# A two-stage image kernel: x loaded in smaller first pieces, chunks normalised one ahead, edge copies moved behind the taps

**Profiler page.** How to read it: one execution, slowest core, us unless ns; L and a number is a source line. 1 busy time by engine, 2 the same in 40 slices (tenths; PEclk the granted TensorE clock), 3 DMA queues, 4 the chain that set the end, 5 groups by cost and what they waited for, 6 DMA issues and landing times.

```text
span 811.4 us, 16901 instructions
## 1 busy us (share of the span) xinstructions
PE 705.3 (87%) x5791; PEld 381.7 (47%) x5791; DVE 650.5 (80%) x1033; ACT 463.8 (57%) x701; POOL 221.4 (27%) x158
## 2 busy tenths in 40 slices
PE   5769997398989999999999999999999679999900
PEld 4546775267753444444444444444444346565500
DVE  6897998979978777777777777777776768888898
ACT  5444553144448666666666666666666457878800
POOL 0000000000001443444334433443344500069700
PEclk9879998799999999999999999999999969999965
DMA  9757553355642222222222223222322161029985
GB/s 381 300 193 250 163 155 97 93 160 164 182 136 78 79 79 94 89 78 78 84 99 78 78 81 101 79 78 83 99 79 65 40 240 46 0 103 358 342 358 210
DMA packets 42691, 112.68 MB, mean 139 GB/s; under 512 B 6696, under 2 KB 6824, under 8 KB 41736
## 3 DMA queue, kind: packets, MB, share of 16 engines
q1 hardware_dynamic: 42632, 111.82, 40.9%
HBM read 71.86 MB, written 33.55 MB: 130 GB/s over the span
## 4 chain that ended last, share of the span: by engine, by line
PE 70%; DVE 19%; issue 3%; ACT 3%; DMA 3%; SPq 1%; DVEq 0%; ACTq 0%
PE bank_h L1215 15%; PE bank_o L1240 14%; PE bank_h L1284 10%; PE bank_w L1233 8%; PE bank_h L1131 8%; PE bank_t L1226 4%; DVE field L756 4%; PE bank_y L1203 3%; PE bank_t L1195 3%; DVE arena L738 2%; PE bank_h L1144 2%; DVE arena L338 2%; DVE field L338 2%; DMA field<-in_xa 1%; PE bank_o L1154 1%
## 5 line engine op out<-in xcount | busy, mean ns | idle before, releaser
L525 POOL TENSOR_TENSOR t_r<-t_var,half 128x8 f32<-128x8 f32 x64 | 104.7, 1636 | 469.3 <-DVE t_var L919 469.3
L637 ACT ACTIVATE arena<-bank_h,b_all 128x1024 f32<-128x1024 f32 x128 | 135.6, 1121 | 0.0
L1215 PE MATMUL bank_h<-y_t,w_c 64*64 64x512 f32 x1024 | 124.8, 602 | 0.8 <-ACT arena L637 0.8
L1240 PE MATMUL bank_o<-arena,w_s 128*64 128x512 f32 x512 | 124.0, 605 | 0.3 <-ACT arena L637 0.3
L1131 PE MATMUL bank_h<-field,arena 64*64 64x256 f32 x1536 | 97.4, 392 | 22.0 <-issue 18.2
L653 ACT ACTIVATE arena<-bank_t 128x512 f32<-128x512 f32 x64 | 38.3, 598 | 134.7 <-DVE t_sum L939 134.6
L970 DVE SCALAR_TENSOR_TENSOR arena<-bank_o,cols,arena 128x512 f32<-128x512 f32 x64 | 48.0, 751 | 81.7 <-PE bank_o L1240 81.6
L1003 DVE SCALAR_TENSOR_TENSOR bank_h<-field,bn,bank_h 128x256 f32<-128x256 f32 (+1 forms) x228 | 94.8, 463 | 16.6 <-PE bank_h L1284 14.3
L582 ACT ACTIVATE field<-bank_h 128x512 f32<-128x512 f32 (+1 forms) x64 | 38.3, 598 | 102.7 <-PE bank_h L1144 102.3
L1131 PEld LDWEIGHTS bank_h<-field,arena 64*64 64x64 f32 x1536 | 64.8, 139 | 47.7 <-issue 27.1
L667 ACT ACTIVATE field<-bank_w 128x512 f32 (+1 forms) x64 | 73.1, 1142 | 12.4 <-DVE bn_parts L975 12.4
(11 more groups left out here) (153 smaller groups left out, 1034.6 us busy)
## 6 DMA issues: line engine op xcount, KB each, us to landing
arena<-in_x_blocks SPq DMA_DIRECT2D x64, 256.0 KB, 2.8
t_dram<-arena SPq DMA_DIRECT2D x64, 256.0 KB, 2.9
arena<-in_taps SPq DMA_DIRECT2D x48, 320.0 KB, 4.9
field<-in_xa SPq DMA_DIRECT2D x7, 2080.0 KB, 15.1
arena<-t_dram SPq DMA_DIRECT2D x24, 512.0 KB, 6.1
out<-arena SPq DMA_DIRECT2D x24, 512.0 KB, 4.2
tap_last<-in_taps SPq DMA_DIRECT2D x16, 320.0 KB, 4.6
field<-t_dram SPq DMA_DIRECT2D x8, 512.0 KB, 7.5
```

What stands on the lines that cost most here:

```text
L525: pool.tensor_tensor(r, t_var[:, (k - 5) % 4, :], half[:], ALU.pow).then_inc(pool_step, 1)
L637: nc.scalar.activation(hidden[:, kk % 2, q, :], bank_h[q][:], ACT.Gelu_apprx_tanh, bias=b1_all[:, q:q + 1]).then_inc(gelu_done, 1)
L1215: last = pe.matmul(bank_h[q][op, g * BLOCK:(g + 1) * BLOCK], w1_c[gp, q * P + o * C:q * P + (o + 1) * C], y_t[gp, kk, :], start=True, stop ...
L1240: last = pe.matmul(bank_o[g * C:(g + 1) * C, :], w2_s[:, q, :], hidden[:, kk, q, g * BLOCK:(g + 1) * BLOCK], start=(q == 0), stop=(q == 1))
```

**Old kernel.**

| what | value |
|---|---|
| median of 3 runs | 813.37 us (812.17 to 814.62) |
| profiled execution, its own time | 813.33 us |
| span of the profile | 811.4 us |
| TensorE busy | 705.3 us (87%) |
| VectorE busy | 650.5 us (80%) |
| ScalarE busy | 463.8 us (57%) |
| GpSimd busy | 221.4 us (27%) |
| mean granted TensorE clock | 0.949 of full speed |

**Task.**

```python
x = x + conv_ref(_ln_c(x), ...)      # channel layernorm; 7x7 depthwise conv; layernorm over
                                     # channels; 64 -> 256 gelu -> 64; scaled by ls
t = _to_tokens(x)
t = t + ffn_ref(_ln_t(t), ...)       # W, batch norm over all tokens, then a scan
                                     # y = sigmoid(Wx_t + y @ V.T) over the image tokens
x = _from_tokens(t, x)

def _ln_c(v, eps=1e-06):
    m = jnp.mean(v, axis=1, keepdims=True)
    s = jnp.var(v, axis=1, keepdims=True)
    return (v - m) / jnp.sqrt(s + eps)
```

**Change tried.** The first quarter of x is loaded in four transfers with a semaphore each. The presets of the edge buffers move from VectorE to GpSimd. ScalarE calls a square root on a scrap column ahead of each of the first two real ones. The first chunk is scaled by its natural half, then its swapped half in two parts. From the first conv sum on, VectorE normalises one chunk further ahead; conv sum 6 of the first image pair moves ahead of the second pair's mean; chunk 9 is centred while the reciprocal is swapped. TensorE runs pairs 28 and 29 ahead of the second pair's squares. The edge copies of chunk 8 are issued after pair 31's step, behind the taps of pairs 32 to 35. The scaled y gets a place of its own and the first two blocks are scaled and the first turned before the last chunk of the convolution; conv sum 6 of the second pair is done in two halves.

```diff
+            for k in range(LOAD // PIECE):
+                sp.dma_start(field[:, k * PIECE * CELL:(k + 1) * PIECE * CELL],
+                             xa[0, :, k * PIECE * CELL:(k + 1) * PIECE * CELL]).then_inc(x_first[k], 16)
+            for c in range(LOAD, C, LOAD):
                 load_x(0, c, LOAD)
...
-                if pair % NATURAL == NATURAL - 1 and pair // NATURAL + 2 < NP * GROUPS:
-                    load_edges(pair // NATURAL + 2)
+                if pair % NATURAL == NATURAL - 1:
+                    chunk = pair // NATURAL + 2
+                    if chunk == GROUPS + 1:
+                        load_edges(GROUPS)
+                    if chunk != GROUPS and chunk < NP * GROUPS:
+                        load_edges(chunk)
...
+            pool.memset(edges[0][:], 1.0)
+            pool.memset(edges[1][:], 1.0).then_inc(edges_set, 1)
...
+            nc.scalar.activation(act_scrap[:], ident[:, 0:1], ACT.Sqrt)
             act.wait_ge(mean_turned, 1)
...
-            for g in range(GROUPS):
+            for g in range(GROUPS - 1):
                 keep_conv(0, g, g % 2)
...
-                if g == GROUPS - 2:
-                    root(1, sum2[:, 0])
+            act.wait_ge(conv_summed, GROUPS - 2)
+            keep_pairs(0, GROUPS - 1, 1, 0, CONV_RING)
+            nc.scalar.activation(act_scrap[:], ident[:, 0:1], ACT.Sqrt)
+            root(1, sum2[:, 0])
+            keep_pairs(0, GROUPS - 1, 1, CONV_RING, NATURAL)
...
-            keep_pairs(1, GROUPS - 1, 1, 0, CONV_RING)
             keep_y(0, 0)
-            keep_pairs(1, GROUPS - 1, 1, CONV_RING, NATURAL)
+            keep_pairs(1, GROUPS - 1, 1, 0, NATURAL)
...
+            def scale_first(from_channel, start, end, r):
+
+                at = cells(0, from_channel + start, from_channel + end)
+                return dve.tensor_tensor(at, at, r.unsqueeze(1).to_broadcast([P, end - start, SPAN]), ALU.mult)
+
             dve.wait_ge(x_r_ready, 1)
+            scale_first(0, 0, NATURAL, sum2[:, 0])
             dve.wait_ge(x_r_kept, 1)
-            norm_part(0, 0, ALU.mult, sum2, 0, 2)
-            norm_part(0, 0, ALU.mult, sum2, 2, NATURAL)
+            scale_first(NATURAL, 0, 2, sum2[:, 1]).then_inc(normed1, 2)
+            scale_first(NATURAL, 2, NATURAL, sum2[:, 1]).then_inc(normed1, 2)
...
-                norm_x(0, g + 3)
+                if g == 0:
+                    norm_x(0, 3)
+                if g < 4:
+                    norm_x(0, g + 4)
...
+            sum_conv(0, 6)
             dve.wait_ge(mean_turned, 2)
...
-            sum_conv(0, 6)
+            norm_part(1, 1, ALU.subtract, sum1, 0, NATURAL)
...
             norm_part(1, 0, ALU.mult, sum2, 0, NATURAL)
-            norm_x(1, 1)
+            norm_part(1, 1, ALU.mult, sum2, 0, NATURAL)
...
-            for g in range(5, GROUPS - 1):
-                sum_conv(1, g)
+            sum_conv(1, 5)
...
             for n in range(AHEAD):
                 scale_y(n, n)
+            sum_conv(1, GROUPS - 2, 0, 2)
+            sum_conv(1, GROUPS - 2, 2, FOLD)
             sum_conv(1, GROUPS - 1, 0, CONV_RING)
...
-            conv(2, 28)
+            conv(2, 30)
             add_squares(1)
             turn_mean(1)
-            conv(28, PAIRS)
+            conv(30, PAIRS)
...
             turn_y(0, 0)
-            conv(ALL_PAIRS - CONV_RING, ALL_PAIRS)
+            conv(ALL_PAIRS - NATURAL, ALL_PAIRS)
```

More of the change, by code:

```diff
@@ L154, in build @@
         hidden = arena[:, 8 * BLOCK:16 * BLOCK].rearrange("p (k q n) -> p k q n", k=2, q=2)
-        y_scaled = arena[:, square2_at:square2_at + 2 * BLOCK].rearrange("p (k n) -> p k n", k=2)
         t_norm = arena[:, square2_at + 4 * BLOCK:square2_at + 6 * BLOCK].rearrange("p (k n) -> p k n", k=2)
@@ L215, in build @@
         w1_g, wt_8 = raw_cols(HID), raw_cols(H)
-        t_square = arena[:, raw_from:raw_from + BLOCK]
+        y_scaled = arena[:, raw_from:raw_from + 2 * BLOCK].rearrange("p (k n) -> p k n", k=2)
+        t_square = arena[:, square2_at:square2_at + BLOCK]
         bank_y = pb("bank_y", 512)
@@ L229, in build @@
         pre = [bank_h[s // 2][:, (s % 2) * 512:(s % 2) * 512 + ROWS_COLS] for s in range(STREAMS)]
+        x_first = [sem(f"x_first{k}") for k in range(LOAD // PIECE)]
         x_in = [sem(f"x_in{k}") for k in range(NP * LOADS)]
@@ L351, in load_x @@
                              xa[m, :, at:at + channels * CELL]).then_inc(x_in[LOADS * m + start // LOAD], 16)
-            for c in range(0, C, LOAD):
+            for k in range(LOAD // PIECE):
+                sp.dma_start(field[:, k * PIECE * CELL:(k + 1) * PIECE * CELL],
+                             xa[0, :, k * PIECE * CELL:(k + 1) * PIECE * CELL]).then_inc(x_first[k], 16)
+            for c in range(LOAD, C, LOAD):
                 load_x(0, c, LOAD)
@@ L562, in square_x @@
                 q = m * LOADS + piece * PIECE // LOAD
-                act.wait_ge(x_in[q], X_LOADED[q])
+                if m == 0 and piece < LOAD // PIECE:
+                    act.wait_ge(x_first[piece], 16)
+                else:
+                    act.wait_ge(x_in[q], X_LOADED[q])
                 if square_free[m, piece]:
@@ L722, in _ @@
             link(last)
-            dve.memset(edges[0][:], 1.0)
-            dve.memset(edges[1][:], 1.0).then_inc(edges_set, 1)
             dve.wait_ge(consts, 1)
@@ L1089, in _ @@
             pe.wait_ge(swap_set, 1)
-            pe.wait_ge(x_in[0], 16)
-            add_x(0, LOAD)
+            for k in range(LOAD // PIECE):
+                pe.wait_ge(x_first[k], 16)
+                add_x(k * PIECE, (k + 1) * PIECE)
             pe.wait_ge(x_in[1], 16)
@@ L1189, in _ @@
             last.then_inc(setup_pe, 1)
-            conv(34, ALL_PAIRS - CONV_RING)
+            conv(34, ALL_PAIRS - NATURAL)
             def turn_t(tile):
```

**After the run.** New time over old: 0.9933, so faster.

The changed kernel took 806.45 us (median of 7 runs, 804.15 to 809.46), beside 812.62 us for the kernel before (7 runs, 810.94 to 814.62): a ratio of 0.9933, 95% interval 0.9916 to 0.9950. That is 5.4 us less, between 4.1 and 6.8. The forecast was 805.0 us in a range of 802.0 to 810.0.

A forecast was written before the change was run, and what follows sets the result against it. Three resources were taken to bound in turn: x's loads and VectorE (head), TensorE (taps), VectorE with SyncE's queue (seam and behind). Gains 5.7 + 2.0 + 0.7 = 8.4 us gave 805.0 us, range 802.0 to 810.0.

The forecast's parts named there:

- the seam: Between the two image pairs: chunk 8 scaled about 2.4 us earlier, taps ahead of edge copies, pair 32 ending about 5.7 us sooner.
- the end of the convolution: TensorE's 1.57 us idle for the first scaled y and part of the 0.63 us turn go: 2.0 us.
- the head: Start of the kernel: earlier square root table load and natural half scaled during the swap, 0.7 us in all, allowing for overlap.
- loading the first quarter of x in four pieces: In the head: brings nothing, since VectorE's sums wait for the second quarter, landed at 13.38 us.
- calling a square root early: In the head: the 1.28 us table load goes, but VectorE's subtraction beside it hides half: 0.6 us.
- scaling the natural half of the first chunk first: In the head: scaling it while the other half is swapped saves about 0.6 us more before the first edges.
- The strongest case against: At the seam: copies land no sooner than taps did, second pair's squares held up, VectorE 5 us late; 817 us; slower 0.03.

**Why the prediction was right, and which term was too large.**

The forecast was 8.4 us less, in three terms: 5.7 at the seam between the image pairs, 2.0 at the end of the convolution, 0.7 in the head. The kernel became 5.4 us faster (4.1 to 6.8), so the side and the range were right and the sum was 3 us too large: about 1 at the seam, up to 1.6 at the end, 0.7 in the head.

**The main cause is the seam.** The kernel before with the seam's changes alone, old head and old end, took 807.17 us beside 811.83: 4.7 us less (3.3 to 6.0), nearly all of what the whole change brings. It has two halves. Pair 32, the first channel pair of the second image pair, needs its tap matrices and its scaled chunk of channels for 32 of its 40 matmuls, and copies of edge rows only for the last 8. Its taps had been queued behind the edge copies, which wait for the scaled chunk: of TensorE's 12.29 us idle the last 9.3 came after the chunk was scaled (149.39 us). And VectorE scaled that chunk later than it could. The kernel before with only the edge copies queued behind the taps gained 1.5 us (-0.2 to 3.2), with only the engines' work rearranged 1.8 (0.3 to 3.2); with both, the order was worth 2.9 on top. Which half is the larger is not shown, nor what each of the rearranged steps gave. The Trainium skill, "DMA: Bandwidth & Descriptors", section "Anatomy of one DMA — SWDGE (gpsimd) path", says that a semaphore wait of a DMA happens on the sequencer that issues it, before dispatch; the trace agrees for SyncE's queue: the taps' issue at 153.49 us stands directly behind the copies' at 149.39 in the kernel before, and the taps are issued by 138.5 in the changed one, ahead of the copies at 144.52.

**The seam's mechanism was right, its 5.7 us about one too many.** The forecast had the chunk scaled 2.4 us sooner, the edge copies landing about 9 us behind it, and so pair 32 ending 5.7 us sooner, and passed this on unchanged. (Its own figures, 4.06 us for the four issues and 5.58 us for the last copy, bring the edges to 156.6 and the term to 5.5; the 5.58 us is that copy's time from issue to landing, not its distance from the others.) Counted from VectorE's reciprocal for the second image pair, which lies just ahead of the seam, the chunk was scaled 2.5 us sooner, the copies arrived 7.8 us behind it, and pair 33 started 6.7 us sooner. What the sum left out is the clock behind the new wait. These are windows of the changed kernel (pair 32's rows and the wait; its edges and pair 33; later pairs). A line has the window and its length, busy us and count of PE, PEld, DVE, ACT and POOL, then the granted clock (1.00 is full), the DMA engines' share and GB/s:

```profile
144.50:152.30 7.80, 3.69 (x32) 1.79 (x32) 7.73 (x6) 0.00 (x0) 0.00 (x0) 0.50 0.29 61
152.30:156.80 4.50, 4.45 (x48) 2.64 (x48) 4.40 (x4) 1.08 (x2) 0.00 (x0) 0.55 0.40 89
158.40:164.50 6.10, 6.10 (x113) 4.33 (x116) 1.59 (x5) 2.17 (x4) 0.00 (x0) 1.00 0.41 117
```

and the window of pair 33 in the kernel before, with that pair's rows:

```profile
162.30:164.60 2.30, 2.30 (x47) 1.42 (x36) 2.30 (x3) 1.09 (x2) 0.00 (x0) 1.00 0.53 158
```

```profile
162.35 1.91 PE L1131 MATMUL bank_h<-field,arena 64*64 64x256 f32 x32
```

Before, TensorE idled, then ran pair 32 in one piece, and the clock was back at full, 2.4 GHz, for pair 33 (1.91 us). Now it runs pair 32's rows at half, 1.2 GHz, waits 4.11 us for the copies, and pair 33 starts at half again: 3.45 us, 1.5 us given back. In all five kernels with the copies behind the taps these rows took 3.45 to 3.64 us; in the three with the copies ahead, 1.91, 1.98 and 2.65. It shows most plainly in the kernel before with only the copies moved behind the taps: pair 32's rows ran at full (1.96 us), TensorE waited 5.84 us for the copies, and pair 33's rows took 3.64 us at a granted clock of 0.50. The Trainium skill, "TensorE: Matmul & The Clock Gate", section "HAM oscillation — how this bites in real kernels", describes a DMA wait between short stretches of matmuls that sends each next stretch off at half clock; these windows agree, 0.50 and 0.55 around the wait. In the changed kernel 5.2 of the 6.7 us were left at the start of pair 34. That the term came as near to the measured 4.7 us as it did is in part luck: the copies came 1.2 us sooner than forecast, and the clock took 1.5 back.

**The end of the convolution was right in the trace and uncertain in the time.** TensorE's wait of 1.57 us for the first scaled y went. With only this part of the changed kernel put back, the first MLP matmuls that repeat from block to block came 2.5 us later, counted from that same reciprocal, beside a forecast of 2.0. The time differs by 0.4 us there, and by 2.2 us between the whole seam without and with the new end (ratios 0.9942 and 0.9915). Some of it is lost in the scan, whose code is the same. From VectorE's last batch-norm aggregate to the first output sum, the three profiled kernels with the new end took 119.85, 119.85 and 119.94 us, the five with the old end 118.16 to 119.38. Why is not known.

**The head's 0.7 us did not show.** It had three parts. That loading the first quarter of x in four pieces brings nothing was right: VectorE's later sums start at 14.53 us, before at 14.55. That calling a square root early hides the half of its table load that mattered, 0.6 us, was right too: from VectorE's variance step ahead of the square root to its reciprocal took 2.04 to 2.48 us in the three executions with the early call and 2.57 to 3.01 in the five without. The Trainium skill, "ScalarE: Activation LUTs", section "What ACT_TABLE_LOAD costs", gives about 1283 ns for the load, and the trace has 1.28 us. That scaling the natural half of the first chunk first saves some 0.6 us more before the first edge copies was wrong: they are issued 4.83 to 4.84 us behind that reciprocal with the new head and 4.68 to 4.95 with the old, a gain of about 0.1 us. But with the whole head put back the kernel took 804.68 us, ratio 0.9915 (0.9887 to 0.9944), which is no slower. The first conv rows start between 44.13 and 45.53 us in the three executions with the new head and between 44.40 and 46.19 in the five with the old: executions of like code differ by twice the gain that was forecast.

**The strongest case against did not come.** It held that the copies would land no sooner than the taps had, and that normalising two chunks behind the first conv sum would hold up the second pair's squares. The copies arrived at 152.35, 14.7 us behind the second reciprocal, where the taps before had let pair 32 start 18.7 us behind it, and the reciprocal itself came no later. (The 817 us given for that case does not add up from its terms: 5 us late on 813.4, less the 2.7 of end and head, is 815.7.)

**What to carry to other kernels.**

Where one queue serves several kinds of transfer, look for an issue that waits on data not ready yet: everything behind it is late, also what could have gone long before, and a row with a long idle and no releaser on the consumer is its mark. Count what the consumer can do with the early part alone; if it must stop again for the rest, that second wait can leave it at the lower clock and take part of the gain back, here 1.5 of 6.7 us. And count stages of two traces from a common event just ahead of the change, for single executions of one kernel can differ by as much as a small change brings.

**What the runs showed that was not expected.**

One kernel's runs spread over 4 to 7 us, and the granted clock goes largely with it: the kernel before with only the copies moved behind the taps took 806.92 us at a mean clock of 0.958 and 813.85 us at 0.945. The traces show where the clock can differ. The same step in the head, of identical code, took 1.23 us for its first two matmuls in the changed kernel's execution (granted clock 0.50 from 36 to 40 us)

```profile
36.04 1.23 PE L1130 MATMUL bank_w<-sum,ident 128*128 128x259 f32 x2 [4.58 <-DVE sum L746]
```

and 0.70 us in that of the changed kernel with the copies put back ahead of the taps (granted clock 1.00)

```profile
36.03 0.70 PE L1126 MATMUL bank_w<-sum,ident 128*128 128x259 f32 x2 [2.90 <-DVE sum L742]
```

though both start within 0.01 us. Later, too, waits of like length end either way: pair 48's rows took 1.96 us behind a wait of 2.91 us in the kernel before, and 3.27 us behind 2.56 us in the changed one:

```profile
201.20 1.96 PE L1131 MATMUL bank_h<-field,arena 64*64 64x256 f32 x32 [2.91 <-issue]
```

```profile
193.45 3.27 PE L1158 MATMUL bank_h<-field,arena 64*64 64x256 f32 x32 [2.56 <-issue]
```

So a wait of this size costs itself and, in some executions, another 1.3 us. That is probably one reason why the parts of the change, at 1 to 2 us each, could hardly be told apart by their times.
